# Attention's output through DRAM with its columns on partitions, normalised by GpSimd and projected without transposes

### What does this kernel compute?

```python
def reference(x, Wq, Wk, Wv, Wo, W_gate, b_gate, W_e, b_e):
    # attention
    q, k, v = (x @ Wq), (x @ Wk), (x @ Wv)      # split in 32, 8 and 8 heads of 16
    q, k = rope(q), rope(k)
    scores = einsum('bkgqd,bkmd->bkgqm', qg, k) / sqrt(16)
    attn = softmax(where(causal, scores, -inf))
    out = einsum('bkgqm,bkmd->bkgqd', attn, v)  # back to (b, s, 512)
    x = layernorm(x + out @ Wo)
    # experts, two of eight for each token
    logits = x @ W_gate + b_gate
    _, top_idx = top_k(logits, 2)
    y_all = relu(einsum('bsd,edh->bseh', x, W_e) + b_e)
    y = take_along_axis(y_all, top_idx[..., None], axis=2)
    return layernorm(x + y.mean(axis=2))
```

### Which lines change?

The two halves of a unit's output are no longer turned. SyncE stores `o_sb` as it is into `o_parts` in DRAM. A job is one half of two units, and there are 16. For each, a DMA reads the 8 x 512 denominators from DRAM spread over all 128 partitions (`few`, 32 on each), VectorE takes the reciprocal, a DMA stores them in `inverse`, another reads them back with each row repeated on 16 partitions (`den`), and another reads the 128 output columns into `attn`, columns on partitions. GpSimd multiplies the two in place. The projection takes its stationary operand straight from `attn`: no gather, no transposes, no copy. It waits for jobs at tiles 0, 8 and 12 only. The jobs lag three units behind the loop, the last ones run in the tile stage. The loop's plan loses its two "ot" uses, SyncE's first three units are written out, the loads of expert weights are moved one expert ahead in order, and ScalarE's square root of the final norm comes one expert tile later in its order.

```diff
 PLAN_STEPS = [".A..B.W.", "A...WB...", "A.BW.", "A.B.W.", "A.B...", "A.B.WW.",
-              "A..B.W.", "AB....W.", "A.B..WW", "A...B", "A..B.", "AWW.B"]
-
-PLACES = {4: ("mt", 1), 27: ("mt", 0), 37: ("ot", 1), 38: ("ot", 0)}
+              "A..B.W.", "AB....W.", "A.B..WW", "A..B", "A.B.", "AWW.B"]
...
-SEQ_LAST = [("mt", 1), ("ot", 1), ("ot", 0)]
-PLAN_LAST = body_plan(["A.BW", "A.BW", "ABW", "ABW", "ABW", "ABW", "ABW."] + ["ABW"] * 5, SEQ_LAST, False)
+SEQ_LAST = [("mt", 1)]
...
-PLAN_LAST = body_plan(["A.BW", "A.BW", "ABW", "ABW", "ABW", "ABW", "ABW."] + ["ABW"] * 5, SEQ_LAST, False)
+SEQ_LAST = [("mt", 1)]
+PLAN_LAST = body_plan(["A.BW"] + ["ABW"] * 11, SEQ_LAST, False)
...
+NEEDS = {0: QT, QT: JOBS - 1, QT + 4: JOBS}
...
+        o_parts = nc.dram_tensor("o_parts", [2 * UNITS, G, 32, CH], F32, kind="Internal").ap()
+        inverse = nc.dram_tensor("inverse", [JOBS, 2 * G, CH], F32, kind="Internal").ap()
...
-        rden = sb("rden", [P, 2, 16], F32)
+        den = sb("den", [P, RING, CH], F32)
+        few = sb("few", [P, RING, 2 * G * CH // P], F32)
+        job_at = sb("job_at", [1, JOBS], I32)
+        store_at = sb("store_at", [1, UNITS], I32)
...
+            def store_out_rows(n, half):
+
+                sp.wait_ge(o_kept, n * 2 + half + 1 + 2)
+                sp.sem_inc(alone, 1)
+                at = sp.value_load(store_at[0:1, bass.ds(n, 1)], min_val=0, max_val=2 * UNITS - 3)
+                sp.dma_start(o_parts[bass.ds(at + 2 * half, 1)].rearrange("u g c t -> (u g c) t"), o_sb[:, half]
+                             ).then_inc(o_stored[half], 16)
+
+            def load_few(n, i, r):
+
+                for half in range(2):
+                    sp.wait_ge(o_stored[half], n * 16 + 16)
+                sp.sem_inc(alone, 1)
+                rows = o_parts[bass.ds(i * 2, 2)].rearrange("u g c t -> (u g) c t")
+                sp.dma_start(few[:, r], rows[:, DH, :]).then_inc(few_loaded[r], 16)
+
+            def store_inverse(i, r):
+
+                sp.wait_ge(few_turned, i + 1)
+                sp.sem_inc(alone, 1)
+                sp.dma_start(inverse[bass.ds(i, 1)].rearrange("u g t -> (u g) t"), few[:, r]).then_inc(inverse_stored[r], 16)
+
+            def load_job(i, r, round):
+
+                sp.wait_ge(inverse_stored[r], round * 16 + 16)
+                sp.sem_inc(alone, 1)
+                at = sp.value_load(job_at[0:1, bass.ds(i, 1)], min_val=0, max_val=(UNITS - 1) * CH)
+                rows = o_parts[bass.ds(i * 2, 2)].rearrange("u g c t -> (u g) c t")
+                sp.dma_start(attn[:, bass.ds(at, CH)], rows[:, 0:DH]).then_inc(job_loaded[r], 16)
+                src = inverse[bass.ds(i, 1)].rearrange("u g t -> (u g) t").unsqueeze(1).to_broadcast([2 * G, DH, CH])
+                sp.dma_start(den[:, r], src).then_inc(job_loaded[r], 16)
+
+            def unit(n, r, round, load, static=3):
                 base = NPRO + n * NUSE
+                if static > 0:
+                    store_out_rows(n - 1, 1)
+                if static > 2:
+                    store_inverse(n - 3, r)
                 max_rows(n, r, 1, base + MT_AT[1])
                 if load:
                     sp.wait_ge(pv_done, n * NSTEP + NPROB)
                     load_unit(n + 2, (r + 2) % RING)
+                if static > 2:
+                    load_job(n - 3, r, round - 1)
+                if static > 1:
+                    load_few(n, n - 2, (r + 1) % RING)
+                store_out_rows(n, 0)
                 max_rows(n + 1, (r + 1) % RING, 0, base + MT_AT[0])
 
-            with sp.Fori(0, 4) as i:
+            for n in range(RING):
+                unit(n, n, 0, True, n)
+            with sp.Fori(1, 4) as i:
                 for k in range(RING):
-                    unit(i * RING + k, k, True)
-            unit(12, 0, True)
-            unit(13, 1, True)
-            unit(14, 2, False)
-            max_rows(UNITS - 1, 0, 1, NPRO + (UNITS - 1) * NUSE + LAST_MT)
+                    unit(i * RING + k, k, i, True)
+            unit(12, 0, 4, True)
+            unit(13, 1, 4, True)
+            unit(14, 2, 4, False)
+            n = UNITS - 1
+            store_out_rows(n - 1, 1)
+            store_inverse(n - 3, 0)
+            max_rows(n, 0, 1, NPRO + n * NUSE + LAST_MT)
+            load_job(n - 3, 0, 4)
+            load_few(n, n - 2, 1)
+            store_out_rows(n, 0)
...
+            store_out_rows(UNITS - 1, 1)
+            store_inverse(UNITS - 3, 1)
+            load_few(UNITS, UNITS - 2, 2)
+            load_few(UNITS, UNITS - 1, 0)
+            load_job(UNITS - 3, 1, 4)
+            sp.wait_ge(pv_done, UNITS * NSTEP + NPROB)
...
+            load_expert(0)
+            load_expert(1)
+            load_resids(1)
+            for i, r in ((UNITS - 2, 2), (UNITS - 1, 0)):
+                store_inverse(i, r)
+            load_expert(2)
+            sp.wait_ge(job_done, UNITS - 2)
+            for i, r, round in ((UNITS - 2, 2, 4), (UNITS - 1, 0, 5)):
+                load_job(i, r, round)
+            with sp.Fori(2, 5) as i:
...
+            pool.iota(job_at[:, :], pattern=[[HKV * CH, B], [CH, KC], [KC * CH, 2]], base=0, channel_multiplier=0).then_inc(const_ready, 1)
+            pool.iota(store_at[:, :], pattern=[[4, UNITS // 2], [1, 2]], base=0, channel_multiplier=0).then_inc(const_ready, 1)
...
+            def job(i, r, round):
+
+                at = pool.value_load(job_at[0:1, bass.ds(i, 1)], min_val=0, max_val=(UNITS - 1) * CH)
+                rows = attn[:, bass.ds(at, CH)]
+                pool.wait_ge(job_loaded[r], round * 32 + 32)
+                settle()
+                pool.tensor_tensor(rows, rows, den[:, r], ALU.mult).then_inc(job_done, 1)
+
+            pool.sem_inc(job_done, 1)
+            for n in range(RING):
+                unit(n, PLAN, True)
+            with pool.Fori(1, (UNITS - 1) // RING) as i:
                 for k in range(RING):
                     unit(i * RING + k, PLAN, True)
+                    job(i * RING + k - 3, k, i - 1)
             unit(UNITS - 1, PLAN_LAST, False)
+            job(UNITS - 4, 0, 4)
...
+                if t == 0:
+                    job(UNITS - 3, 1, 4)
+                if t in (2, 3):
+                    job(UNITS - 4 + t, (t + 0) % RING, t + 2)
...
-            def gather_attn(t, par):
-
-
-                start = CH + (t // QT) * (HKV * CH) + (t % QT) * 64 if isinstance(t, int) else (
-                    CH + (t // QT) * (HKV * CH - QT * 64) + t * 64)
-                src = attn[:, bass.ds(start, HKV * CH)].rearrange("p (j c) -> p j c", c=CH)
-                nc.scalar.activation(a_tok[:, par].rearrange("p (j c) -> p j c", c=64), src[:, :, 0:64], ACT.Copy
-                                     ).then_inc(a_ready, 1)
-
-            def unit(n, out_at, ahead):
+            def unit(n, ahead):
                 for s in range(2, NSTEP):
                     weights(n, s)
                     if s == 6:
                         act.wait_ge(pv_done, n * NSTEP + 4 + NPROB)
-                        act.wait_ge(sm_ready, NPRO + n * NUSE - NUSE + OT_AT[0] + 1)
+                        act.wait_ge(o_stored[0], n * 16 + 16)
                         keep_out(0, n)
                 if ahead:
                     weights(n + 1, 0)
                     weights(n + 1, 1)
-                else:
-
-                    act.wait_ge(sm_free, NPRO + n * NUSE)
-                    gather_attn(0, 0)
                 act.wait_ge(pv_done, n * NSTEP + NSTEP + NPROB)
-                act.wait_ge(sm_ready, NPRO + n * NUSE + out_at + 1)
+                act.wait_ge(o_stored[1], n * 16 + 16)
                 keep_out(1, n)
 
             weights(0, 0)
             weights(0, 1)
             with act.Fori(0, (UNITS - 1) // RING) as i:
                 for k in range(RING):
-                    unit(i * RING + k, OT_AT[1], True)
-            unit(UNITS - 1, LAST_OT, False)
-
-
-            def turn_attn(t):
-                act.wait_ge(trA_ready, t + 1)
-                nc.scalar.activation(a_T[:, t % 2].rearrange("p k n -> p (k n)"), turn_bank[min(t, 1)], ACT.Copy
-                                     ).then_inc(trA_kept, 1)
+                    unit(i * RING + k, True)
+            unit(UNITS - 1, False)
...
-                    else:
-                        half = use[1]
-                        slot = (n + 1 - (half if back else 0)) * CH + half * 256
-                        o_t = sm[:, par].rearrange("p (q c) -> p q c", c=VW)
-                        nc.vector.reciprocal(rden[:, half, :], o_t[:, :, DH]).then_inc(dve_own, 1)
-                        outs += 1
-                        dve.wait_ge(dve_own, own0 + outs)
-                        nc.vector.tensor_tensor(attn[:, bass.ds(slot, 256)].rearrange("p (q c) -> p q c", c=DH),
-                                                o_t[:, :, 0:DH], rden[:, half, :].unsqueeze(2).to_broadcast([P, 16, DH]),
-                                                ALU.mult).then_inc(sm_free, 1)
...
```

(131 more changed lines are left out.)

21 lines of the change are left out of this document (4 added, 17 removed).

### Where does the old version spend its time?

The page is one execution under the profiler, slowest core; times in us unless marked ns, Lnnn a source line. Parts: engine busy times, 40 slices in busy tenths (PEclk is TensorE's granted clock), DMA queues, the critical chain, the costliest instruction groups (busy, mean ns, idle before and its releaser), DMA issues.

```text
span 838.4 us, 16979 instructions
## 1 busy us (share of the span) xinstructions
PE 789.4 (94%) x4706; PEld 385.3 (46%) x4738; DVE 584.9 (70%) x1198; ACT 424.3 (51%) x650; POOL 233.1 (28%) x432
## 2 busy tenths in 40 slices
PE   6999989999999999999999999988999889999990
PEld 2545634344344434444443444433887444444440
DVE  3659868888888888888888888840578562112666
ACT  0322246665676667567666657765554323233231
POOL 3334221222123122212312221221165500006363
PEclk9999969999999999999999999997999899999996
DMA  9755221220331133022202302001689674548987
GB/s 330 250 126 125 94 65 28 56 56 2 54 54 36 19 54 54 5 50 54 47 8 54 54 16 39 1 27 32 195 301 368 237 273 131 146 128 234 283 229 205
DMA packets 54455, 94.76 MB, mean 113 GB/s; under 512 B 9168, under 2 KB 21968, under 8 KB 54416
## 3 DMA queue, kind: packets, MB, share of 16 engines
q1 hardware_dynamic: 42720, 67.28, 30.2%
q0 software_dynamic: 6080, 16.78, 7.2%
q10 hardware_dynamic: 5616, 10.23, 3.2%
HBM read 59.00 MB, written 32.77 MB: 109 GB/s over the span
## 4 chain that ended last, share of the span: by engine, by line
PE 79%; DVE 9%; issue 4%; DMA 3%; DVEq 2%; ACT 1%; SPq 0%; POOL 0%; POOLq 0%; ACTq 0%
PE ot L1412 17%; PE sm L1373 16%; PE st L1396 16%; PE st L1521 11%; PE st L1327 5%; PE st L1476 4%; PE sm L1371 3%; PE sm L1384 2%; DVEq L1248 2%; PE ot L1327 1%; DVE stat L1067 1%; DVE early L1278 1%; DMA x_res<-x 1%; DVE early L1251 1%; DVE pmax L1010 1%
## 5 line engine op out<-in xcount | busy, mean ns | idle before, releaser
L1010 DVE TENSOR_REDUCE pmax<-sm 128x1 f32<-128x512 f32 (+3 forms) x432 | 268.5, 666 | 55.8 <-PE sm L1373 55.4
L842 ACT ACTIVATE arena<-st 128x1024 f32<-128x1024 f32 (+2 forms) x288 | 240.1, 881 | 90.4 <-PE st L1396 85.3
L1373 PE MATMUL sm<-k_ring,arena 96*128 96x512 bf16 (+3 forms) x768 | 207.7, 330 | 2.0 <-issue 0.3
L1396 PE MATMUL st<-arena,k_ring 99*128 99x512 bf16 (+3 forms) x768 | 186.1, 331 | 3.7 <-ACT arena L842 3.4
L1521 PE MATMUL st<-arena,early 128*128 x312 | 143.8, 604 | 5.3 <-ACT early L902 4.5
L1412 PE MATMUL ot<-arena,v_ring 128*32 128x512 f32 (+2 forms) x1152 | 128.5, 538 | 1.7 <-ACT o_sb L834 1.7
L708 POOL TENSOR_SCALAR_AFFINE_SELECT arena<-arena 128x512 f32<-128x512 f32 x96 | 60.5, 638 | 235.1 <-ACT arena L842 235.0
L1008 DVE TENSOR_REDUCE nmax<-sm 128x1 f32<-128x384 f32 (+3 forms) x176 | 101.7, 635 | 8.1 <-PE sm L1373 5.2
L1373 PEld LDWEIGHTS sm<-k_ring,arena 96*128 96x128 bf16 x768 | 72.9, 98 | 74.8 <-DVE pmax L1010 29.9
L1396 PEld LDWEIGHTS st<-arena,k_ring 99*128 99x128 bf16 x768 | 64.3, 98 | 70.3 <-issue 26.9
L842 ACT ACTIVATE early<-st 128x256 f32<-128x256 f32 (+1 forms) x96 | 55.8, 605 | 71.9 <-PE st L1396 71.9
(11 more groups left out here) (182 smaller groups left out, 699.1 us busy)
## 6 DMA issues: line engine op xcount, KB each, us to landing
attn<-routed SPq DMA_DIRECT2D x39, 256.0 KB, 3.2
experts_out<-early ACTq DMA_DIRECT2D x39, 256.0 KB, 3.4
arena<-we SPq DMA_DIRECT2D x8, 1024.0 KB, 8.0
arena<-q_parts SPq DMA_DIRECT2D x16, 384.0 KB, 4.4
attn<-xT SPq DMA_DIRECT2D x4, 1024.0 KB, 9.4
arena<-q_parts SPq DMA_DIRECT2D x16, 256.0 KB, 4.3
x_res<-x SPq DMA_DIRECT2D x16, 256.0 KB, 4.5
q_parts<-early SPq DMA_DIRECT2D x24, 128.0 KB, 2.2
```

The source lines that it names most:

```text
L842: nc.scalar.activation(probs_at[s % NPROB][:, 2 * hp:2 * hp + 2, 0:w], st[:, 2 * hp:2 * hp + 2, 0:w], ACT.Exp, scale=SCALE).then_inc(exp_d ...
L1010: return nc.vector.tensor_reduce(dst, src, AX.X, ALU.max)
L1373: ins = nc.tensor.matmul(sm[:, par, col:col + w], q_ring[0:ROWS, r, q_col(h, qt * P):q_col(h, qt * P) + P], k_ring[0:ROWS, r, k0:k0 + w], ...
L1396: ins = nc.tensor.matmul(st[:, h, 0:CH - c0], k_ring[0:MROW + 3, r, kb * P:(kb + 1) * P], q_ring[0:MROW + 3, r, q_col(h, half * CH) + c0:q ...
```

### How long did it take before?

| | before |
|---|---|
| time, median of 3 runs | 843.32 us (841.43 to 843.53) |
| profiled execution, its time | 840.17 us |
| span of its trace | 838.4 us |
| TensorE matmul busy | 789.4 us (94%), 4706 instructions |
| TensorE weight load busy | 385.3 us (46%) |
| VectorE busy | 584.9 us (70%), 1198 instructions |
| ScalarE busy | 424.3 us (51%), 650 instructions |
| GpSimd busy | 233.1 us (28%), 432 instructions |
| chain that ended last | TensorE 79%, VectorE 9%, issue 4%, DMA 3% |
| bytes moved by DMA | 94.76 MB |

### What was expected?

The prediction took TensorE to bound both attention and the projection. Savings of 16 us (loop), 2 us (end of attention) and 5 us (tile stage) sum to 23 us, from 843.3 to 820 us, range 808 to 836.

### Faster or slower?

The kernel now needs 1.2% more time.

The changed kernel takes 850.6 us (median of 7 runs, 847.77 to 854.31) against 840.19 us for the kernel before on the same chips (7 runs, 837.8 to 843.53, among them the three that stand above): ratio 1.0125, 95% interval 1.0089 to 1.0162. It is slower by about 10 us, where 23 us faster was forecast. The profiled execution took 850.6 us, its span is 848.9 us.

A forecast was written before the change was run, and what follows sets the result against it.

The forecast's parts named there:

- hidden behind eight projections: Tile stage: the last blocks' trips through DRAM, about 15 us, hide behind eight projections of over 3.5 us each.
- five hops: After attention: the last blocks need some five hops through DRAM, estimated at about 15 us.
- The turns in the loop: Attention loop: removing 32 groups of four transposes of the output saves about 0.5 us each, 16 us.
- The loop's round trips: Attention loop: the sum of 23 us saved charges no time for the new stores and loads.
- the prediction's own bad case: SyncE's queue: scores wait 1.5 us a unit for maxima, 24 us; last trips stall projection; 847 us, slower 0.11.
- The end of attention: Between attention and projection: last copy, turn, reciprocal and product no longer stand ahead of the first projection, saving 2 us.
- The tile stage, forecast as 5 us: Projection: removing 16 groups of transposes saves 5 us, not the full 0.6 us x 16 = 10 us.
- this bound: Tile stage: about 6 us of VectorE's waits for the projection can shrink before VectorE's own chain bounds.

### Why was the prediction wrong?

The main cause of the outcome: after attention, the last output blocks go through dependent round trips to DRAM (stored, their softmax denominators loaded, inverted and stored, the inverses and the blocks loaded), and these were put into orders of work (SyncE's queue and GpSimd's program) in which things needed much sooner stand behind them. The tile stage, taken from VectorE's sum z (projection plus x) of tile 0 to that of tile 13, grew from 55.75 to 71.22 us. With the round trips after attention (the tail's) left out and those of the loop kept it took 53.55 us, and the kernel 834.1 us instead of 850.6. With the trips kept, but the rows of x loaded through ScalarE's queue and GpSimd's last two products moved to where they are needed, the kernel took 838.7 us, level with the kernel before (ratio 0.9993, 0.9962 to 1.0023).

**The tail was said to be hidden behind eight projections. This is the step that failed.** The prediction took the last blocks' five hops as some 15 us of latency, an estimate for which it named no row, and set them against the first reader of the blocks, the projection of tile 8. The hops took longer (the last load of the chain was issued at 605.95 us, 24.9 us behind the last copy of an output block), and still no projection waited for a block. What the prediction did not ask is what else waits while they run. In the new kernel, SyncE was busy with the trips until 588.61 us, when it issued two expert loads of 1 MB, then the rows of x for tiles 2 and 3, then the 16 KB of inverses. The rows were waited for 8.77 us and the inverses landed after 9.76 us. SyncE stood waiting for them, so the rows for tiles 4 and 5 were issued only at 607.72 us, and those for tile 4 landed 8.86 us later. Loading the rows through ScalarE's queue cut VectorE's waits for x from 13.9 to 4.4 us, but the stage only from 71.2 to 68.0 us, as a second gate lay behind the first: GpSimd waited 8.08 us for the inverses of a block that tile 8 needs, with a small step of tile 3's normalising behind it in its order. With that product moved as well, the stage took 58.9 us.

The Trainium skill (DMA: Bandwidth & Descriptors, Queues, rings and completion order) says that on each DMA engine the descriptors of one queue are consumed in ring order, and that the engine takes turns between queues packet by packet. The trace with the rows of x in ScalarE's queue fits that: the rows for tile 3 (256 KB) left 1.5 us behind two expert loads of 1 MB and were there 7.4 us later, while a store of inverses of 16 KB, issued 1.9 us after them in the queue of the expert loads, took 9.39 us. The rows for tile 2 left ahead of these loads, so part of the 9.5 us by which VectorE's waits shrank is the earlier place in the order and not the other queue; the two were not tried apart.

**The turns in the loop (two groups of four transposes in each of 16 units), forecast as 32 x 0.5 = 16 us, were worth 6.4 us,** as measured with every round trip left out. The size of a group was nearly right: made twice, the groups cost 14.9 us, 0.47 us each. What failed was to read the price of adding as the gain of removing. TensorE was busy 443 of the 450 us from 130 to 580 us, but between the copies of its two halves a unit gave back 0.38 us for its two groups, since behind the place of the turns the scores now wait for ScalarE's exponentials: from the matmul ahead of them it is 0.65 us instead of 0.28. A busy share near 100% says that TensorE is first, not how far behind the next engine is.

**The loop's round trips were taken as free, and cost 4.0 us** (449.00 against 444.97 us with all trips left out). In ordinary units all of it lies between a unit's second copy and the next unit's first. The mechanism of the prediction's own bad case, the row of maxima late in SyncE's queue, is real and small. In the new kernel's timeline the copy of the maxima is ready and SyncE first issues a store of inverses; then the scores wait 0.71 us for the row:

```profile
209.08 0.22 DVE L1095 COPY mt_sb<-sm 48x128 bf16<-48x128 bf16 x1
...
209.49 0.33 SPq L561 DMA_DIRECT2D inverse<-few  x1
...
209.97 0.88 SPq L521 DMA_DIRECT2D arena<-mt_sb  x1
...
212.37 0.60 PE L1453 MATMUL st<-arena,k_ring 99*128 99x512 bf16 x2 [0.71 <-DMA arena<-mt_sb]
```

Such waits of TensorE sum to 1.9 us in 130 to 540 us. The rest of the 4.0 us is not settled. Over the first two units, where blocks are stored but no denominators are loaded or inverted yet, the trips cost only 0.14 us together, so the stores of blocks alone cost little. VectorE's 16 new reciprocals of 0.35 us, which stand between reductions that TensorE's banks wait for, are a candidate that was not tried apart. The bad case was said to cost 1.5 us a unit, 24 us in all, and to make 847 us. That the kernel came out near it, at 850.6 us, is luck: most of the loss is in the tile stage, and there it is not the projection that stalls for the blocks.

**The end of attention, forecast as 2 us, gave 4.2 us.** From ScalarE's last copy of an output block to the first sum z it is 3.83 instead of 8.05 us. The mechanism held: the steps ahead of the projection had taken 2.4 us. The size was too small, as the first projection also ran faster: before, with the waits for the turns ahead of it, it took 5.43 us, against 3.67 us for a later one, and in 580 to 600 us the granted clock was 0.91 before and 1.00 after.

**The tile stage, forecast as 5 us, gave 1.8 us** when nothing disturbed it (53.92 us without round trips, 55.75 before). Without round trips the first five sums come 3.4 to 3.9 us apart, but the last nine are 4.36 us apart on average, where they were 4.27 before: from 620 to 640 us TensorE is busy 17.41 of 20 us and VectorE 16.41. The pace there is VectorE's chain of normalising and routing, of short steps that wait for each other: the sums of tiles 10 to 13 come 4.2 to 4.4 us apart, and between them the chain of waits stays on VectorE. The prediction named this bound, but let it come too late. Shorter waits of VectorE for the projection turned into waits of TensorE for VectorE's routing, 6.3 us from 580 to 660 us without round trips where it had been 1.8 before.

Put together: 6.4 + 4.2 + 1.8 is about 12 us for the turns, as measured with every trip left out (828.4 against 840.4 us), where 23 us were forecast. The trips, forecast as nothing, cost 4.0 us in the loop and 17.3 us in the tile stage. That makes 9 us slower; ahead of the first copy of an output block another 2.4 us were added, for which no cause was found, and behind z of tile 13 it was 0.8 us less.

### What carries over to other kernels?

When a result is sent through DRAM, the question is not only when its reader needs it, but who stands behind each wait and each transfer of the trip, in every queue and every engine's program: put a wait that can be late after everything that is due before it, and small urgent loads in a queue that carries no large ones. Open all such gates before judging: here opening the first gave 3 us of the stage, as the second stood behind it, and opening the second as well gave 9 us more. And price a removal by the engine that comes next, for example by adding the same work once more and comparing: here adding cost 0.88 us a unit and removing gave 0.38.

### What was not expected of the hardware?

A store of 16 KB, 1.6 us to landing in the loop, took 9.76 us with 2 MB of weights and two sets of rows of 256 KB issued ahead of it in the same queue and 1 MB behind it. With only the two sets of rows ahead of it, and 1 MB of weights still behind it, it landed after 3.0 us at most. The Trainium skill (DMA: Bandwidth & Descriptors, Anatomy of one DMA) gives a fixed cost of about 2.0 us for one transfer on GpSimd's path; the 1.6 us of this store, which is on SyncE's, is near it, and in the tail the queue ahead was the larger part.

A stalled stage also pays with its clock: TensorE, busy 10.38 of 20 us from 600 to 620 us, was granted 0.68 of its full clock there on average, between its levels of 1.2 and 2.4 GHz, and the projection of one tile right after the first long wait took 6.67 us, where 3.75 us is usual.
